# Start of an attention and mixture-of-experts kernel: order of the first seven projections, the connectivity chain and the norms on three engines

**Profiler page.** How to read it: one execution, slowest core, us unless ns; L and a number is a source line. 1 busy time by engine, 2 the same in 40 slices (tenths; PEclk the granted TensorE clock), 3 DMA queues, 4 the chain that set the end, 5 groups by cost and what they waited for, 6 DMA issues and landing times.

```text
span 664.1 us, 13523 instructions
## 1 busy us (share of the span) xinstructions
PE 531.9 (80%) x3870; PEld 495.5 (75%) x3871; DVE 469.1 (71%) x1062; ACT 331.7 (50%) x637; POOL 343.0 (52%) x370
## 2 busy tenths in 40 slices
PE   7996999999989866767404999999999999998000
PEld 2775889999888756667303999999999999997000
DVE  6559787888888888883576676676666666664493
ACT  1462344444444322222322777676776767763393
POOL 2204556578878787878670124334343343434294
PEclk9797999999999978877655999999999999999555
DMA  9336101112122222122164223232222322311893
GB/s 318 48 66 167 33 32 34 33 56 65 65 64 65 64 64 65 63 65 66 57 192 110 55 76 97 65 95 83 76 95 63 95 80 79 95 48 65 299 347 129
DMA packets 38811, 62.00 MB, mean 93 GB/s; under 512 B 9397, under 2 KB 27728, under 8 KB 38256
## 3 DMA queue, kind: packets, MB, share of 16 engines
q1 hardware_dynamic: 30144, 41.21, 21.2%
q0 software_dynamic: 6816, 18.69, 7.7%
q10 hardware_dynamic: 1808, 1.58, 0.9%
HBM read 33.10 MB, written 26.83 MB: 90 GB/s over the span
## 4 chain that ended last, share of the span: by engine, by line
PE 53%; POOL 20%; issue 11%; DVE 5%; DMA 5%; ACT 4%; SPq 1%; POOLq 0%; DVEq 0%; ACTq 0%
POOL wval L712 8%; POOL rows_in L850 8%; PE psC L687 6%; PE psC L688 6%; PE psC L692 6%; PE psA L1428 5%; PE psC L1455 5%; PE psA L668 3%; PE psA L669 3%; PE psA L670 3%; PE psB L669 3%; PE psB L668 3%; PE psB L670 3%; PE psT L637 3%; PE psC L1428 2%
## 5 line engine op out<-in xcount | busy, mean ns | idle before, releaser
L595 POOL DMA_INDIRECT rows_back<-ysb,xid x78 | 93.5, 1199 | 172.3 <-DVE xid L543 159.2
L1455 PE MATMUL psC<-con,wval 128*128 128x128 f32 x896 | 114.4, 290 | 30.6 <-POOL wval L712 30.6
L1455 PEld LDWEIGHTS psC<-con,wval 128*128 128x128 f32 x896 | 111.2, 205 | 33.5 <-issue 33.4
L712 POOL TENSOR_TENSOR wval<-fw,V 128x1792 f32<-128x1792 f32 x32 | 103.2, 3245 | 25.5 <-DVE fw L1036 24.1
L687 PE MATMUL psC<-w2l,hTh 128*128 x312 | 84.0, 302 | 0.0
L688 PE MATMUL psC<-w2h,hTh 128*128 x312 | 77.4, 282 | 0.0
L850 POOL DMA_INDIRECT rows_in<-Q,slots x64 | 64.1, 1002 | 23.6 <-issue 23.3
L524 DVE TENSOR_TENSOR w1l<-w1r,w1h 128x1024 fp32r<-128x1024 f32 x39 | 47.8, 1225 | 31.2 <-issue 30.4
L984 DVE TENSOR_TENSOR prod<-psB,K 128x1792 f32<-128x1792 f32 x32 | 64.3, 2014 | 6.4 <-ACT psB L1323 5.3
L996 DVE TENSOR_REDUCE raw<-prod 128x112 f32<-128x1792 f32 x32 | 63.2, 1999 | 0.0
L687 PEld LDWEIGHTS psC<-w2l,hTh 128*128 128x128 f32 x312 | 59.6, 191 | 0.0
(11 more groups left out here) (215 smaller groups left out, 1291.2 us busy)
## 6 DMA issues: line engine op xcount, KB each, us to landing
xg<-rows_in SPq DMA_DIRECT2D x39, 258.0 KB, 2.7
yp<-rows_back SPq DMA_DIRECT2D x16, 512.0 KB, 5.0
xs<-in_x SPq DMA_DIRECT2D x4, 1024.0 KB, 11.4
w1r<-in_w SPq DMA_DIRECT2D x8, 512.0 KB, 3.7
w2r<-in_w SPq DMA_DIRECT2D x8, 512.0 KB
out_x<-fin SPq DMA_DIRECT2D x8, 512.0 KB, 3.3
rows_in<-fill SPq DMA_DIRECT2D x11, 258.0 KB, 5.3
rows_back<-ysb,xid POOLq DMA_INDIRECT x78, 2.4
```

The lines of the kernel that those rows point to most:

```text
L595: nc.gpsimd.indirect_dma_start(rows_back, bass.IndirectOffsetOnAxis(ap=xid[:, k, b:b + 1], axis=0), ysb[:, k, b, :], None).then_inc(s_yst[ ...
L712: return on.tensor_tensor(wval[:, c, lo * D:hi * D].rearrange("p (a d) -> p a d", d=DH), fw[:, c, lo * H:hi * H].rearrange("p (a o) -> p a ...
L1455: mm = nc.tensor.matmul(psW[:, (i * C + c) * P:(i * C + c + 1) * P], wval[:, c, w * D + i * P:w * D + (i + 1) * P], ident, start=(w == 0), ...
```

**Starting point.**

- time, median of 3: 665.66 us (665.2 to 666.22)
- the profiled execution's own time: 665.96 us
- its span: 664.1 us
- mean granted TensorE clock: 0.898 of full speed
- busy: TensorE matmul, VectorE, GpSimd, ScalarE: 80%, 71%, 52%, 50% of the span
- chain that ended last: TensorE, GpSimd, issue: 53%, 20%, 11% of the span

**Task.**

```python
def attn(x, ...):                       # 4 sequences of 1024 rows, D = 256, 16 heads, window of 7
    Q, K, V = heads(wq), heads(wk), heads(wv)
    scores = einsum('bhld,bhlwd->bhlw', Q, Kp[:, :, idx]) / sqrt(DH)
    attn = softmax(scores)
    h = gelu(pos @ cw1 + cb1); h = gelu(h @ cw2 + cb2)      # per head, no rows of x in it
    conn = softmax(h @ cw3 + cb3)                           # one number per head and place in the window
    fw = attn * conn
    fw = fw / (fw.sum(-1) + 1e-9)
    return einsum('bhlw,bhlwd->bhld', fw, Vp[:, :, idx]) @ wo.T + bo

x = x + layernorm(attn(layernorm(x)))
x = x + layernorm(moe(layernorm(x)))    # 8 experts, the best 2 of each row
```

**Patch.**

`AHEAD` goes from 6 to 7. TensorE transposes unit 0 by itself and then each of the next units inside the projection of the one before it, between Q and K; the projections of these units stand one step behind the norm instead of two. ScalarE stores them in the last but one stage of a step. The connectivity chain is cut into parts that stand among the four quarters of the first norm's statistics on VectorE, and its exponentials come at earlier units on ScalarE and TensorE. Splitting the output bias comes after it. Unit 6, now an ahead unit, is normalised ahead of the first exponentials.

```diff
-        AHEAD = 6
+        AHEAD = 7
...
 # VectorE
-            for i, n in enumerate((3, 0, 1, 2)):
-                ln1(i, n)
...
+            ln1(0, 3)
             v.wait_ge(s_small, 16 * SMALL)
-            put(bo_raw).then_inc(s_bo, 1)
...
             nc.vector.tensor_scalar(cn[:, 4, :], cn[:, 0, :], posn[0:WH, :], None,
                                     ALU.mult).then_inc(s_cn, 1)
             v.wait_ge(s_cn, 1)
             nc.vector.tensor_tensor(cn[:, 4, :], cn[:, 4, :], cn[:, 1, :], ALU.add).then_inc(s_cn, 1)
+            ln1(1, 0)
             v.wait_ge(s_cna, 1)
...
             nc.vector.tensor_tensor(cn[:, 4, :], cn[:, 4, :], cn[:, 2, :], ALU.add).then_inc(s_cn, 1)
+            ln1(2, 1)
             v.wait_ge(s_cna, 2)
...
+            ln1(3, 2)
             v.wait_ge(s_cna, 3)
...
+            put(bo_raw).then_inc(s_bo, 1)
...
             v.wait_ge(s_cnp, 2)
             nc.vector.tensor_copy(conn[:, :], psQd[:, 0:WH]).then_inc(s_cn, 1)
 # ScalarE
+            def gelu(n):
+                act.wait_ge(s_cn, 3 * n + 2)
+                nc.scalar.activation(cn[:, 5, :], cn[:, 4, :], ACT.Gelu).then_inc(s_cna, 1)
             def connect(w, k):
-                if isinstance(w, int) and w == 3:
-                    for n in range(2):
-                        act.wait_ge(s_cn, 3 * n + 2)
-                        nc.scalar.activation(cn[:, 5, :], cn[:, 4, :], ACT.Gelu).then_inc(s_cna, 1)
-                elif isinstance(w, int) and w == 4:
+                if isinstance(w, int) and w == 0:
+                    gelu(0)
+                elif isinstance(w, int) and w == 2:
+                    gelu(1)
+                elif isinstance(w, int) and w == 3:
                     act.wait_ge(s_cn, 11)
                     nc.scalar.activation(crow[:, 2, :], crow[:, 1, :], ACT.Exp).then_inc(s_cna, 1)
-            run_steps(act, NU, [(1, evac_xT_ahead), (0, norm1_ahead), (2, evac_qkv), (9, norm3),
-                                (1, evac_xT_then), (8, shift_x), (9, evac_x2T), (6, expo),
-                                (7, evac_attT), (9, evac_logits), (5, copy_q), (13, w2_high),
-                                (0, norm1_then), (0, connect)])
+            run_steps(act, NU, [(5, first_q), (0, norm1_ahead), (0, evac_xT_ahead), (0, connect),
+                                (2, evac_qkv_then), (9, norm3), (1, evac_xT_then), (8, shift_x),
+                                (9, evac_x2T), (6, expo), (7, evac_attT), (9, evac_logits),
+                                (5, copy_q), (13, w2_high), (1, evac_qkv_ahead), (0, norm1_then)])
 # TensorE
+            def turn_first(w, k):
+                if isinstance(w, int) and w == 0:
+                    turn(w)
...
             def qkv(w, k):
                 pe.wait_ge(s_xT, w + 1)
+                if isinstance(w, int) and w == 0:
+                    pe.wait_ge(s_wq, 16)
...
                 project(psQ, 0).then_inc(s_q, 1)
+                if is_ahead(w) and is_ahead(w + 1):
+                    turn(w + 1)
                 need(pe, s_ks, w)
                 project(psK, 1).then_inc(s_k, 1)
...
             def connect(w, k):
-                if isinstance(w, int) and w == 2:
+                if isinstance(w, int) and w == 0:
                     pe.wait_ge(s_cn, 8)
...
-                elif isinstance(w, int) and w == 3:
+                elif isinstance(w, int) and w == 1:
                     pe.wait_ge(s_cn, 14)
...
-            run_steps(pe, NU, [(1, turn_x), (2, qkv_ahead), (7, window_sum(0)), (9, turn_x2),
+            run_steps(pe, NU, [(0, turn_first), (1, qkv_ahead), (1, turn_then), (7, window_sum(0)), (9, turn_x2),
                                (7, window_sum(1)), (9, logits), (10, count_pairs), (7, out_product),
                                (1, qkv_then), (2, connect)], 2, NU)
```

More of the change, by code:

```diff
@@ L965, in _ @@
                                     ALU.mult).then_inc(s_cn, 1)
+            put(bo_raw).then_inc(s_bo, 1)
+            v.wait_ge(s_bo, 1)
+            nc.vector.scalar_tensor_tensor(bo_mid, bo3[:, 0, :], later(0), bo_raw, ALU.mult,
+                                           ALU.add).then_inc(s_bo, 1)
+            v.wait_ge(s_bo, 2)
+            put(bo_mid).then_inc(s_bo, 1)
+            v.wait_ge(s_bo, 3)
+            nc.vector.scalar_tensor_tensor(bo_low, bo3[:, 0, :], later(1), bo_mid, ALU.mult,
+                                           ALU.add).then_inc(s_bo, 1)
+            v.wait_ge(s_bo, 4)
+            put(bo_low).then_inc(s_bo, 1)
             v.wait_ge(s_cnp, 2)
@@ L1316, in evac_qkv, with evac_qkv_ahead, evac_qkv_then, first_q @@
                 mv.then_inc(s_vs, more)
+            def evac_qkv_ahead(w, k):
+                if is_ahead(w):
+                    evac_qkv(w, k)
+            def evac_qkv_then(w, k):
+                if not is_ahead(w):
+                    evac_qkv(w, k)
+            def first_q(u, k):
+                if isinstance(u, int) and u == 0:
+                    queries(u)
             def copy_q(u, k):
+                if not (isinstance(u, int) and u == 0):
+                    queries(u)
+            def queries(u):
                 act.wait_ge(s_qs, u + 3)
@@ L1411, in _, with turn_then, turn @@
             pe.wait_ge(s_zero, 8)
-            def turn_x(w, k):
+            def turn_first(w, k):
+                if isinstance(w, int) and w == 0:
+                    turn(w)
+            def turn_then(w, k):
+                if not is_ahead(w):
+                    turn(w)
+            def turn(w):
                 pe.wait_ge(s_xn, C * w + C)
@@ L1462, in out_product @@
             def out_product(u, k):
+                if isinstance(u, int) and u == 0:
+                    pe.wait_ge(s_w, 32)
+                    pe.wait_ge(s_bo, 5)
                 pe.wait_ge(s_aT, u + 1)
@@ L1512, in connect @@
                                      stop=True).then_inc(s_cnp, 1)
-                    pe.wait_ge(s_w, 32)
-                    pe.wait_ge(s_bo, 5)
-            pe.wait_ge(s_wq, 16)
             APART = 8
-            run_steps(pe, NU, [(1, turn_x), (2, qkv_ahead), (7, window_sum(0)), (9, turn_x2),
+            run_steps(pe, NU, [(0, turn_first), (1, qkv_ahead), (1, turn_then), (7, window_sum(0)), (9, turn_x2),
                                (7, window_sum(1)), (9, logits), (10, count_pairs), (7, out_product),
```

**Forecast.** It took VectorE's wait until the first score product at 46.52 and TensorE's idling from 46.5 to 60 as the bounds; 2 us plus about 4 us won, 6 in all, gave 660 us, range 656 to 664.5.

**Outcome.** Run time went up by 0.78%.

| | before | after |
|---|---|---|
| time, median of 4 | 665.43 us | 670.76 us (669.64 to 671.39) |
| ratio, 95% interval | | 1.0078 (1.0058 to 1.0099) |
| profiled span | 664.1 us | 669.5 us |
| mean granted TensorE clock | 0.898 | 0.891 |

A forecast was written before the change was run, and what follows sets the result against it.

The forecast's parts named there:

- The step that failed: Second quarter's statistics on VectorE, at 11.14 before: put some 2 us later, behind the small inputs' landing.
- Unit 0 ends about when it did, near 26: TensorE's projection of unit 0: its K and V still wait for unit 1's norm, so it ends near 26.
- the first product starts near 44.3: First score product, at 46.52 before: after three units at 3.45 + 1.73 + 0.44 us, 2 us won.
- Two readings of the old trace: TensorE's idle time from 46.5 to 60 laid to unit 5's norm; unit 0's Q and K 5.98 us against 3.45.
- The second term: Units 4 to 6 run through TensorE's idle stretch; VectorE's own chain then wins about 4 us over units 1 to 3.
- The third step: From 135.54 the chain runs through GpSimd, its work unchanged, so the whole later part shifts: 6 us in all.
- The slow case: Small inputs several us late, TensorE idle inside unit 0, first product past 50, about 668 us; slower given 0.07.
- Rival: The new order on TensorE and ScalarE loses by itself: 665 us or more; no chance given.

**Why the prediction was wrong.**

**The main cause.** The change moves VectorE's wait for all nine small inputs from behind the four quarters of the first norm's statistics, where it cost nothing, to ahead of the second quarter. The inputs land at 22.8 us, so VectorE idles for 12.27 us, the second quarter's statistics start at 23.2 instead of 11.1, and unit 1's norm and every projection behind it follow: the first score product starts at 56.8 instead of 46.5. The wait added alone to the old kernel took 675.55 us (665.62 without); the change with the connectivity chain put back behind the four quarters took 657.41, and with a semaphore of their own for the first two loads 656.34.

**The step that failed** is the size of one term. The forecast put the second quarter "some 2 us later" because of the small inputs. It came 12 us later. The figure had no row behind it: the old timeline shows the last of these loads issued at 10 us and the first use, at 24.12, with no wait, so all it says of the landing is that it lies between, and the forecast took the early end. The old trace's DMA view narrows it to the late end: the queue with the small inputs moved 48 packets from 12 to 16 us, 77 from 16 to 20, 343 from 20 to 23 and none from 23 to 27. So the landing near 23 us could be read before the change was run.

**What hung on it.** "Unit 0 ends about when it did, near 26" and "the first product starts near 44.3" fell with it: TensorE projected unit 0's Q from 15.2, then waited for unit 1's norm until 30.95 to transpose, with unit 0's K and V behind that in order. The rest of that sum was close. With a semaphore of their own for the first two loads the second quarter came 2.3 us later than in the old kernel, as the forecast had assumed; unit 0 then ended at 26.0 and the first product started at 45.44, so 1.1 us were won where 2 had been forecast. With the connectivity chain behind all four quarters the second quarter stayed at 11.28 and the first product came at 43.34, 3.2 us early.

**Two readings of the old trace were off, without changing the sum.** The norm behind the first exponentials, which ends TensorE's idle time at 57.30, is unit 6's (on ScalarE at 56.16), not unit 5's (at 42.32): unit 5's projection stood behind unit 6's transposes. And 3.45 us against the slow 5.98 is the chain's figure beside the timeline's; the timeline has 3.62 for the same work.

**The second term, 4 us over the first units from running units 4 to 6 through TensorE's idle time, held and was a little small.** From the first product to unit 6's weighing of V the kernel before takes 106.1 us and the change 100.4, with or without the wait: 5.7 us. With six units ahead instead of seven 5.0 of them are gone, and the time is 675.38 us instead of 670.76. As forecast, no projection stands between the first window sum and the second any more.

**The third step held to about 1 us:** from the point where the chain runs through GpSimd the later part shifts. At unit 6 the change stands 4.5 us late, at the end 5.3. With the two semaphores unit 6 stood 6.8 us early and the span of the same execution was 8.0 us shorter; the rest came from behind that point and is not explained.

**The slow case was named, and priced near the truth:** small inputs several us late, first product past 50, 668 us; measured 56.8 and 670.8. It was given 0.07. An input that, by the timeline, lands anywhere between 11 and 24 us, with a wait for it right in front of the chain that sets the start, called for about even odds.

**Rival, fallen:** that transposes between a unit's Q and K, and stores late in ScalarE's step, get in each other's way. The same order took 656.34 us with a wait for the first two loads alone ahead of the second quarter.

Why the loads land at 22.8 us is read, not isolated. In the trace of the change the queue moves its 448 KB load in large packets up to 20 us, beside the input, and some 346 small packets only after that. With the expert bias's single elements issued later the small inputs still landed at 22.63, in one run. The other queue's share of the engines from 16 to 20 us was then 57.7% instead of 104.3%, and this queue moved 0.16 MB instead of 0.15. As far as a mean over 16 engines tells, the crowd in that stretch does not set its pace; what does stays open. The Trainium skill, "DMA: Bandwidth & Descriptors", section "Queues, rings and completion order", says that each DMA engine takes turns, packet by packet, between the queues that have work for it and works off one queue's ring in order. By that rule a small load starts behind a large one issued earlier on the same queue, wherever the two use the same engine, and the trace agrees on the order (52 and 64 mostly large packets from 12 to 20 us, 346 small ones from 20 to 23). The Trainium skill's same page, section "Rules for kernel authors", adds that a leading broadcast of c copies confines a DMA to at most c engines, which would be seven here; no run here shows it.

**What to carry to other kernels.**

A wait that costs nothing in a trace only bounds when its data lands; before such a wait is moved ahead, find out when the data is there, from the DMA view by stretch (here the old kernel's own view had it) or from one run with the wait alone. Split the semaphore of a group of loads by what the first step needs: here two loads of nine were there at 13 us and the others at 23, and that alone turned a loss of 5 us into a gain of 9. Judge the parts of a change one by one: a win of over 8 us was hidden behind one wait.

**What the runs showed of the hardware.**

Small loads landed late behind a large one on their queue: the last three, of 1 KB each, were issued from 6.4 to 9.2 us and were there only at 22.8, behind 448 KB on the same queue and beside the input's 4 MB on another. The two 14 KB loads at the head of that queue were there at 13.0. No run issued them in another order, so how much of this is the place in the queue is not shown.

A short idle stretch on TensorE can cost twice. With six units ahead it idled 2.08 us before a transpose and 2.59 us before the first window sum shortly behind it; the mean granted clock from 70 to 75 us was 0.50 of full, the lower level of 1.2 GHz, where the change with seven units had 1.00, and the sum took 8.48 us instead of 6.41. A single idle stretch of 1.58 us, at 42.6 us in the change with the connectivity chain behind, was not followed by a fall: the granted clock from 40 to 50 us stayed at 1.00.
